# Attention scores from stacked high and low parts of q and k

## The edit

A unit becomes two heads: 16 units a group, four score banks, two banks for the turned probabilities (still three turns a step). For each pair of heads 96 rows are put together in SBUF: q as (high, low, high) and k as (high, high, low), 32 rows each, k with zeros where the heads don't match. One matmul over the 96 rows then gives the three products, and the mask's stays as it was. `kb` and its masks of heads go; 24 transfers on SyncE's queue build `k_rows` once, 12 build `q_rows` for each group. q is made after unit 9 rather than in the last unit.

```diff
-HEADS = [(0, 3), (3, 3), (6, 2)]
+NS, NT = 4, 3
+NH = HH // NS
+KROWS = 3 * NH * HD
-CHUNKS = [(0, 4), (4, 4), (8, 2)]
+CHUNKS = [(0, 4), (4, 3), (7, 3)]
-PV_FIRST, PV_SECOND = 11, 5
+PV_FIRST, PV_SECOND = 13, 5
+Q_DMAS = 3 * NS
+K_DMAS = 3 * NS * NH
-S_BANKS, T_BANKS = 3, 3
+S_BANKS, T_BANKS = 4, 2
...
+                def stack_k():
+                    sp.wait_ge(k_zero, 1)
+                    sp.wait_ge(k_hi_ready, 1)
+                    for part, k in enumerate((k_hi, k_hi, k_lo)):
+                        if part == 2:
+                            sp.wait_ge(k_ready, 2)
+                        for i in range(NS):
+                            for a in range(NH):
+                                r, p0 = (part * NH + a) * HD, (i * NH + a) * HD
+                                sp.dma_start(k_rows[r:r + HD, :, :, i, a * KV:(a + 1) * KV],
+                                             k[p0:p0 + HD].bitcast(FP32)).then_inc(k_in, 16)
+                def stack_q(g):
+                    sp.wait_ge(q_his, g + 1)
+                    for part, q in ((0, q_hi), (2, q_hi), (1, q_lo)):
+                        if part == 1:
+                            sp.wait_ge(m_free, q_use(g) + 2)
+                        for i in range(NS):
+                            n = NH * HD
+                            sp.dma_start(q_rows[part * n:(part + 1) * n, g % 2, :, i, :], q[i * n:(i + 1) * n].bitcast(FP32)).then_inc(q_in, 16)
+                stack_k()
+                stack_q(0)
                 sp.wait_ge(v_added, 2)
                 blocks_of_v(0)
...
-                load_fc(0, shared_fc)
-                load_pj(0, shared_pj)
-                store_y2(BG - 1, GROUPS - 2)
+                for g in range(GROUPS - 1):
+                    if g >= 2:
+                        store_y2(g - 2)
+                    if g == BG:
+                        sp.wait_ge(pv_done, BG * 2 + 2)
+                        load_v(1, 1)
+                    stack_q(g + 1)
+                    if g == BG - 1:
+                        sp.wait_ge(pv_done, BG * 2 + 1)
+                        load_v(1, 0)
+                    if g == BG:
+                        load_fc(0, shared_fc)
+                        load_pj(0, shared_pj)
...
+            nc.gpsimd.memset(k_rows[:, :, :, :, :], 0.0).then_inc(k_zero, 1)
...
-                mm(out, qh, kh, start=True, stop=False)
-                mm(out, qh, kl, start=False, stop=False)
-                mm(out, ql, kh, start=False, stop=False)
-                mm(out, ident_r[:, :], mask_big[:, bass.ds(g * GT + j, 1), :].to_broadcast([P, nh, KV]), start=False, stop=True)\
+                out = s_bank[u % S_BANKS][:, 0:NH * KV]
+                mm(out, q_rows[:, par, hf, i, j * P:(j + 1) * P].bitcast(FP32R), k_rows[:, bass.ds(b, 1), hf, i, :].bitcast(FP32R), start=True, stop=False)
+                mm(out, ident_r[:, :], mask_big[:, bass.ds(g * GT + j, 1), :].to_broadcast([P, NH, KV]), start=False, stop=True)\
...
-                pe.wait_ge(q_first, g + 1)
+                pe.wait_ge(q_in, (g + 1) * (Q_DMAS * 16))
                 for u in range(UNITS):
-                    if u == Q_UNIT and more:
-                        q_product(base)
                     scores(g, b, par, u)
...
+                    if u == 9 and more:
+                        q_product(base)
+                        base += 1
...
+                    if u == 10 and more:      # ScalarE
+                        q_hi_of(base)
...
+                    if u == 11 and more:      # VectorE
+                        q_lo_of(g + 1)
+                        base += 1
```

More of the change, by code:

```diff
@@ L153, in att_sb @@
             return attention.enter_context(nc.sbuf_tensor(name, shape, dt))
-        kb = att_sb("kb", [P, B, 2, HALVES, HW], FP32R)
+        k_t = att_sb("k_t", [P, B, HALVES, KV])
+        k_hi = att_sb("k_hi", [P, B, HALVES, KV], FP32R)
+        k_lo = att_sb("k_lo", [P, B, HALVES, KV], FP32R)
+        k_rows = att_sb("k_rows", [KROWS, B, HALVES, NS, NH * KV])
         mask_big = att_sb("mask_big", [P, TILES, KV], FP32R)
         vs = att_sb("vs", [P, HALVES, NCH, P])
-        q_hi = att_sb("q_hi", [P, 2, HALVES, GN], FP32R)
-        q_lo = att_sb("q_lo", [P, 2, HALVES, GN], FP32R)
+        q_hi = att_sb("q_hi", [P, HALVES, GN], FP32R)
+        q_lo = att_sb("q_lo", [P, HALVES, GN], FP32R)
+        q_rows = att_sb("q_rows", [KROWS, 2, HALVES, NS, GN])
         prob = att_sb("prob", [P, STEPS, HW])
@@ L273, in build @@
         mask_ready = sem("mask_ready")
-        kb_ready = [[sem(f"kb_ready_{b}{hf}") for hf in range(HALVES)] for b in range(B)]
+        k_zero = sem("k_zero")
+        k_in = sem("k_in")
+        q_in = sem("q_in")
         tanh_ready = sem("tanh_ready")
@@ L286, in build @@
         t_full = sem("t_full")
-        t_free = [sem(f"t_free_{i}") for i in range(T_BANKS)]
+        t_free = [sem(f"t_free_{i}") for i in range(NT)]
         pv_done = sem("pv_done")
@@ L335, in build @@
         block = ctx.enter_context(nc.Block())
-        x_bank, y_bank, h_bank = t_bank[0], (pv_bank, t_bank[1]), (*s_bank, t_bank[2])
+        x_bank, y_bank, h_bank = t_bank[0], (pv_bank, t_bank[1]), s_bank
         M_ALL = 5 * GROUPS
@@ L349, in hi_base, with q_use, unit, turn_unit @@
             return (1, 2, g * 2 - 1)[before]
-        def unit(v):
-            n, i = divmod(v % UNITS, NB)
+        def q_use(g):
+            return (1, 3, 5)[g] if g < 3 else 5 * (g - 1)
+        def unit(u):
+            n, i = divmod(u, NS)
             return (n, i) + divmod(n, GT)
+        def turn_unit(v):
+            n, i = divmod(v % TURNS, NT)
+            return (n, i) + divmod(n, GT)
+        def late(u):
+            n, i = divmod(u, NS)
+            return (n - 1) * NT + i if i < NT else None
         def rows(c0, m):
@@ L415, in load_v, with store_y2 @@
                     sp.dma_start(vs[:, hf], vx[b, hf].rearrange("(c p) f -> p c f", p=P)).then_inc(ld_v[hf], 16)
[L417 to L420, removed]
+                def store_y2(g):
+                    sp.wait_ge(y2_ready, g + 1)
+                    sp.dma_start(x_rows[g * GN:(g + 1) * GN, :].rearrange("(t p) d -> p t d", p=P), y2[:, :, :]).then_inc(rows_stored, 16)
                 for hf in range(HALVES):
@@ L427, in _ @@
                 sp.dma_start(b2_all[:, NE, :], bproj_s.rearrange("(a n) -> a n", a=1).to_broadcast([P, D])).then_inc(ld_b2, 16)
[L429 to L433, removed]
                 def load_fc(slot, w):
@@ L451, in _ @@
                 shared_pj = wproj_s.rearrange("(a k) n -> a k n", a=1)
-                load_fc(0, shared_fc)
-                load_pj(0, shared_pj)
-                store_y2(BG - 1, GROUPS - 2)
+                for g in range(GROUPS - 1):
[11 more added lines that the diff above has]
+                        load_pj(0, shared_pj)
+                store_y2(GROUPS - 3)
                 sp.wait_ge(rows_stored, 16 * (GROUPS - 1))
                 load_x(x_rows, 0)
-                store_y2(GROUPS - 2, GROUPS - 1)
+                store_y2(GROUPS - 2)
                 sp.wait_ge(xt_full, 1)
                 load_x(x_rows, BN)
-                store_y2(GROUPS - 1, GROUPS)
+                store_y2(GROUPS - 1)
                 sp.wait_ge(rows_stored, 16 * GROUPS + 16)
@@ L517, in _ @@
             nc.gpsimd.memset(ident[:, :], 0.0).then_inc(c_pool, 1)
-            nc.gpsimd.memset(head_rows[:, :], 1.0).then_inc(c_pool, 1)
             nc.gpsimd.memset(neg_half[:, :], -0.5).then_inc(c_pool, 1)
             pool.sem_inc(s_free, S_BANKS)
-            pool.sem_inc(t_full, UNITS - NB + 1)
-            for i in range(T_BANKS):
+            pool.sem_inc(t_full, TURNS - NT + 1)
+            for i in range(NT):
                 pool.sem_inc(t_free[i], 1)
@@ L559, in power @@
                 nc.gpsimd.tensor_tensor(rstd[:, :], veps[:, :], neg_half[:, :], ALU.pow).then_inc(rstd_ready, 1)
[L562 to L570, removed]
+            with pool.Fori(0, 2 * GROUPS) as n:
                 power(n)
@@ L637, in _ @@
             for k in range(KC):
-                bank = (t_bank[2], t_bank[0])[k]
+                bank = (s_bank[3], t_bank[0])[k]
                 for b in range(B):
@@ L688, in scores @@
                 n, i, hf, j = unit(u)
-                h0, nh = HEADS[i]
-                ql, qh = (q[:, par, hf, j * P:(j + 1) * P] for q in (q_lo, q_hi))
                 pe.wait_ge(s_free, g * UNITS + u + 1)
[L693 to L696, removed]
-                mm(out, qh, kh, start=True, stop=False)
-                mm(out, qh, kl, start=False, stop=False)
-                mm(out, ql, kh, start=False, stop=False)
-                mm(out, ident_r[:, :], mask_big[:, bass.ds(g * GT + j, 1), :].to_broadcast([P, nh, KV]), start=False, stop=True)\
+                out = s_bank[u % S_BANKS][:, 0:NH * KV]
+                mm(out, q_rows[:, par, hf, i, j * P:(j + 1) * P].bitcast(FP32R), k_rows[:, bass.ds(b, 1), hf, i, :].bitcast(FP32R), start=True, stop=False)
```

(81 more changed lines are left out.)

41 lines of the change are left out of this document (9 added, 32 removed).

## The computation

```python
def _L0_xattn_ref(q, k, v, attention_mask, Wq, bq, Wk, bk, Wv, bv):
    qp = (q @ Wq.T + bq).reshape(b, t_q, h, d // h).transpose(0, 2, 1, 3)
    kp = (k @ Wk.T + bk).reshape(b, t_kv, h, d // h).transpose(0, 2, 1, 3)
    vp = (v @ Wv.T + bv).reshape(b, t_kv, h, d // h).transpose(0, 2, 1, 3)
    scores = jnp.einsum('bhqd,bhkd->bhqk', qp, kp) / jnp.sqrt(jnp.float32(d))
    scores = jnp.where((attention_mask == 1)[:, None, :, :], -jnp.inf, scores)
    attn = jax.nn.softmax(scores, axis=-1)
    out = jnp.einsum('bhqk,bhkd->bhqd', attn, vp)
    return out.transpose(0, 2, 1, 3).reshape(b, t_q, d)

x = x + jnp.tanh(g_xattn[0]) * _L0_xattn_ref(_layernorm(x), ctx, ctx, mask, Wq, bq, Wk, bk, Wv, bv)
# then 8 experts of 256 -> 1024 -> 256, two for each row, and a shared one
x = x + jnp.tanh(g_ffn[0]) * _L0_ffn_ref(_layernorm(x), Wfc_s, bfc_s, Wproj_s, bproj_s, Wr, Wfc, bfc, Wproj, bproj)
```

## Baseline

| what | before |
|---|---|
| measured time | 607.02 us |
| profiled execution | 604.62 us, span 602.9 us |
| TensorE (PE) busy | 562.7 us, 93% |
| VectorE (DVE) busy | 486.7 us, 81% |
| ScalarE (ACT) busy | 379.0 us, 63% |
| GpSimd (POOL) busy | 161.7 us, 27% |
| last exponential of the attention starts | 209.4 us |
| median time from issue to landing, `x_rows<-y`, 256 KB | 2.2 us |

### One profiled run, no edit

The page is one execution under the profiler, slowest core; times in us unless marked ns, Lnnn a source line. Parts: engine busy times, 40 slices in busy tenths (PEclk is TensorE's granted clock), DMA queues, the critical chain, the costliest instruction groups (busy, mean ns, idle before and its releaser), DMA issues.

```text
span 602.9 us, 14085 instructions
## 1 busy us (share of the span) xinstructions
PE 562.7 (93%) x4557; PEld 520.0 (86%) x4557; DVE 486.7 (81%) x1062; ACT 379.0 (63%) x1143; POOL 161.7 (27%) x186
## 2 busy tenths in 40 slices
PE   5889899899998979899999999999999999999993
PEld 4677677677776759899999999999999999999993
DVE  3767767677687688967899989989998998998588
ACT  2668786777787862225577767757766775776230
POOL 2211000000010012002345535544553554452100
PEclk9979999999999998899999999999999999999998
DMA  8670000061001011071577676667657767761462
GB/s 228 193 213 38 19 1 20 14 198 49 0 18 34 4 36 37 18 278 38 179 244 253 188 236 224 213 216 213 245 185 234 235 207 214 219 221 37 138 202 96
DMA packets 68263, 84.95 MB, mean 141 GB/s; under 512 B 10182, under 2 KB 59206, under 8 KB 68102
## 3 DMA queue, kind: packets, MB, share of 16 engines
q1 hardware_dynamic: 63813, 74.30, 38.4%
q0 software_dynamic: 4416, 10.24, 5.8%
HBM read 73.19 MB, written 13.16 MB: 143 GB/s over the span
## 4 chain that ended last, share of the span: by engine, by line
PE 60%; issue 31%; DVE 7%; POOL 1%; ACT 0%; POOLq 0%; ACTq 0%; DVEq 0%
PE scores L837 20%; PE products_pv L851 15%; PE turned L851 14%; PE turned L837 7%; PE turned L823 2%; DVE X L1527 1%; POOL kb L567 1%; PE turned L680 1%; PE misc L898 1%; POOL rstd L559 0%; DVE negmax L1136 0%; DVE pj_lo L1306 0%; PE turned L669 0%; DVE top_i L1380 0%; DVE ht_lo L1327 0%
## 5 line engine op out<-in xcount | busy, mean ns | idle before, releaser
L946 ACT ACTIVATE prob<-scores,negmax 128x154 f32<-128x154 f32 x256 | 96.9, 396 | 41.9 <-DVE negmax L1136 41.6
L1039 ACT ACTIVATE h_f<-scores,b_now 128x256 f32<-128x256 f32 x186 | 78.1, 472 | 59.4 <-PE scores L837 39.7
L837 PE MATMUL scores<-rows_turned_hi,fc_hi 128*128 128x256 f32 x372 | 103.9, 279 | 0.0
L837 PE MATMUL scores<-rows_turned_hi,fc_lo 128*128 128x256 f32 x372 | 103.6, 278 | 0.0
L837 PE MATMUL scores<-rows_turned_lo,fc_hi 128*128 128x256 f32 x372 | 103.5, 278 | 0.0
L976 ACT ACTIVATE pj_hi<-raw_pj 128x512 fp32r<-128x512 f32 x100 | 60.2, 627 | 68.7 <-PE turned L851 68.7
L1327 DVE TENSOR_TENSOR ht_lo<-h_f,ht_hi 128x512 fp32r<-128x512 f32 x124 | 85.5, 690 | 3.4
L1136 DVE TENSOR_REDUCE negmax<-scores 128x3 f32<-128x462 f32 (+1 forms) x96 | 55.2, 581 | 32.1 <-PE scores L700 31.3
L851 PE MATMUL products_pv<-pj_hi,ht_hi 128*128 128x256 f32 x248 | 73.7, 297 | 2.5 <-DVE ht_lo L1327 2.5
L592 POOL DMA_INDIRECT rows<-x_rows,src_row x46 | 51.6, 1123 | 75.3 <-issue 47.1
L851 PE MATMUL products_pv<-pj_lo,ht_hi 128*128 128x256 f32 x248 | 71.0, 286 | 0.0
(11 more groups left out here) (189 smaller groups left out, 1494.9 us busy)
## 6 DMA issues: line engine op xcount, KB each, us to landing
raw_pj<-in_L_ffn_Wproj_dram SPq DMA_DIRECT2D x46, 512.0 KB, 5.0
raw_fc<-in_L_ffn_Wfc_dram SPq DMA_DIRECT2D x23, 1024.0 KB, 4.9
v_blocks<-zeros SPq DMA_DIRECT2D x4, 640.0 KB, 8.0
vs<-v_blocks SPq DMA_DIRECT2D x4, 640.0 KB, 4.6
z_of_choice<-z_rows SPq DMA_DIRECT2D x4, 640.0 KB, 7.6
X<-in_x_dram SPq DMA_DIRECT2D x8, 256.0 KB, 5.4
x_rows<-y SPq DMA_DIRECT2D x8, 256.0 KB, 2.2
raw_fc<-in_L_ffn_Wfc_s_dram SPq DMA_DIRECT2D x2, 1024.0 KB
```

The source lines that it names most:

```text
L837: last = mm(h_bank[p][:, c * BN:(c + 1) * BN], w[:, k, hid], xx[:, k, :], start=k == 0 and i == 0, stop=k == KC - 1 and i == 2)
L946: last = A(prob[:, n, h * KV:(h + 1) * KV], s_bank[u % S_BANKS][:, (h - h0) * KV:(h - h0 + 1) * KV], ACT.Exp, bias=negmax[:, par, j, hf, h ...
L1039: last = A(h_f[:, p, c, :], h_bank[p][:, c * BN:(c + 1) * BN], ACT.Gelu_apprx_tanh, bias=b1_now[:, par, 2 * p + c:2 * p + c + 1])
```

## On the chip

Run time went up by 10.1%.

The changed kernel takes 667.4 us (median of 4 runs, 664.61 to 672.98) where the kernel before takes 607.03: the ratio is 1.1009, 95% interval 1.097 to 1.1049. The profiled execution took 664.61 us.

What follows compares the result with a forecast made beforehand. The prediction took TensorE as the fullest engine before, and q's transfer loop as setting later groups after. About 17 us lost at the start against about 10 won made it 7 us slower: 614 us, range 599 to 630.

Steps and rivals of the forecast that it cites:

- The delayed start: Before the first scores: 36 issues at about 0.45 us plus 2.2 us landing, 14 to 15 us lost.
- The second group: Its q waits in SyncE's order behind the work on v, so the first group lasts about 27 us, 3 more.
- The length of a group: Later groups take about 22.5 us each, so seven groups win 7 to 14 us.
- the loop: Later groups: eleven units of ScalarE, q's high part, 12 issues (5.4 us), landing (2.2 us), then the next first maxima.
- the expected gain: TensorE's score matmuls: two of four per unit dropped, an estimated 4.5 us a group off the fullest engine.
- The other side: Score banks and late turns hide q's loop: 20 us a group, 28 won against 17 lost, 596 us; faster 0.25.

## Looking back

### Why the prediction had the side right and the size wrong

The prediction was 614 us (599 to 630), slower with a chance of 0.71. The kernel became slower, by 60 us instead of 7. The side came out right through the start of the stage alone: the groups, which were to win about 10 us and soften the loss, lost more than the start did.

**The main cause.** Putting q and k together by transfers costs the time at the start and in every group. 36 transfers ahead of the first group delay the first exponential by 23.0 us. The eight groups lose 36.5 us more, 6.3 of them in the first, where the second group's q is issued only behind the work on v. In the later ones q must be made in the middle of a group so that 12 transfers can be issued in time. There TensorE's queue waits 1.8 us before the product for q and 2.5 us before the turn of the attention's output, the granted clock falls to 0.88, and groups 3 to 7 (from first maxima to first maxima) take 28.7 us instead of 24.2. The runs show it. Without the 24 transfers of k the kernel took 650.3 us instead of 667.4. Without the later transfers of q and with q's product back in the last unit it took 626.3 us, and groups 3 to 7 took 24.0. That leaves 19 us over the kernel before, where the first exponential is 23 us late.

**The delayed start: right step, too small.** The prediction put 14 to 15 us on 36 issues at about 0.45 us. They took 0.60 us each with 0.04 between, 22.5 us in all, and began at 19.83 us, because SyncE was busy with loads until then and not just until 17.8. The price was taken from single issues of other shapes (0.37 to 0.56 us); the same rows also have seven loads of x in 6.27 us, 0.90 each, which it left aside.

The Trainium skill's page "DMA: Bandwidth & Descriptors", section "Issuing engines are not separate DMA queues", calls the time to initiate a transfer "usually small relative to the DMA itself". For one transfer of this kernel it is the smaller part, 0.60 us of issue against 2.0 us of landing; for twelve in a row on one queue it isn't: their issues took 7.6 us, and the last one landed 2.0 us after its issue.

**The second group: right step, too small.** It was to begin 27 us after the first, 3 later than before the change, behind the work on v in SyncE's order. It began after 30.7 us (44.61 to 75.30). The rows that the prediction used come to more than 27: 2.9 us from the first scores to the first transfer of v, 18.8 of work on v, 5.4 of issues and 2.2 of landing are 29.3. The issues took 7.7 us.

**The length of a group: the step that failed.** The prediction had 22.5 us a group, less than the 24.10 of before, and won 7 to 14 us on seven groups. Groups 3 to 7 took 28.7 us. Its loop, from a group's first scores over the high part of q and 12 transfers to the next first scores, is in the trace: in one group 18.4 us up to the transfers (15.1 predicted, from ScalarE's share of work), 7.6 of issues (5.4) and about 2.1 of landing (2.2). The first of these was sized by an engine's busy time. But it goes through TensorE, VectorE and ScalarE in turn, with the wait for y turned and part of the matmuls at the lower clock level (a stacked score matmul 0.26 us instead of 0.14).

**And the loop wasn't the only bound.** With q's later transfers left out, groups 3 to 7 took 29.4 us, no less than with them, at a granted clock of 0.77 to 0.88 and with the same two waits in TensorE's queue. With matmuls that nobody reads put before TensorE's waits, which raised the clock to 0.94 to 1.00, but with the transfers, they took 27.6 us. With the transfers left out and such matmuls in place they took 26.1, and in one of them, 25.1 us long, TensorE's own work was 17.3 us. Only q's product at the end of the group, without the transfers, brought 24.0. The prediction saw that q moved to the middle and priced only the transfers behind it, not the waits for VectorE and ScalarE that the move puts in TensorE's queue. With all transfers and q at the end, the wait for q is 10 us a group and the kernel takes 693.2 us, so the move couldn't be had without its price.

**Of the expected gain next to nothing came.** The prediction read TensorE as the fullest engine, 22.21 of 24.10 us, and counted its 4.5 us as time that a group could lose. In the run with q at the end and no later transfers the score matmuls were halved and TensorE busy for 19.06 us of 23.99: the group was as long as before. Over all eight groups, from the first exponential to the last, that run took 182.5 us against 186.3 before, 3.8 us less, where 4.5 us a group had been counted; what it won lies in the first two groups (41.8 us together instead of 46.5). In the later ones TensorE spent the time that it no longer needed for scores waiting for VectorE and ScalarE: 1.8, 2.05 and 1.1 us in one group, where the same waits were 0.5, 0.7 and 0.3 before. Part of the gain went into the clock as well. With each stacked matmul done three times, so that TensorE had its old number of score matmuls, the kernel without q's later transfers took 648.6 us instead of 660.6, at a granted clock of 1.00 instead of 0.77 to 0.90.

The Trainium skill's page "TensorE: Matmul & The Clock Gate", section "What's actually happening", says that "the default state is throttled, and activity releases the throttle". The runs agree in kind: with q in the middle of the group, repeats and fillers that nobody reads raised the granted clock of groups 3 to 7, without q's later transfers, from values between 0.77 and 0.88 to values between 0.94 and 1.00.

**The other side**, 20 us a group and 596 us, didn't come: without q's later transfers and with q at the end, the first two groups took 21.0 and 20.8 us, but in no run did groups 3 to 7 average less than 24.0.

**What stays open.** What sets the 24 us of a later group wasn't isolated; no engine is full there with q at the end (TensorE 19.1, ScalarE 18.6, VectorE 16.7 of 24.0 us), and the granted clock was 0.93. The smaller units and the halved matmuls weren't run apart from each other, so it isn't shown whether TensorE bound the kernel before and the smaller units took back what the halving gave, or whether the waits bound it all along. Moving q's product and moving the output's turn weren't run apart either. Fewer and larger transfers for the same rows weren't tried.

### What to carry to other kernels

Before on-chip transfers replace matmuls, count them on the queue that issues them: a dozen small ones in a row cost their issues one after another and the landing, and what has to be ready in time for them moves forward and takes its waits along into an in-order queue. A nearly full engine need not give back the time that is taken off it, if its queue also holds waits for the engines that it feeds: look at what the idle time before each of its instructions waits for, and ask which of them grow when it gets faster. When two causes seem to compete, take both away in one run, since each alone can hide behind the other.

### What the runs showed of the hardware

- The issue of a transfer from SBUF to SBUF of 32 partitions with two runs of 1 KB each took 0.60 us on SyncE's queue (median of 96), where one of 256 KB over 128 partitions took 0.37 to 0.40 us (`x_rows<-y`): the smaller transfer was the dearer one to issue. Size isn't the whole of it in either direction: the seven loads of x in a row, 256 KB each, took 6.58 us to issue.
- Less work for TensorE lowered its granted clock: in the run without q's later transfers the single waits in the group shown were at most 2.5 us, and the granted clock of the two stretches shown was 0.77 and 0.78; two more matmuls a unit, nothing else changed, went with 1.00 and 12 us less time (648.6 instead of 660.6).
